# Loading x and u as 16 KB runs of 64 rows, and moving them to their partitions with VectorE transposes

### What does this kernel compute?

```python
def reference(x, adj, u):            # x, u: 8192 x 64 f32; adj: 8192 x 8192 f32
    keep = (u >= 0.1)
    x_drop = x * keep / (1.0 - 0.1)
    y = x + adj @ x_drop
    m = mean(y, axis=-1); v = var(y, axis=-1)
    return (y - m) / sqrt(v + 1e-5)
```

### What does the change do?

x and u are each loaded in 4 transfers of 512 KB, one to each group of 32 partitions, in runs of 16 KB (64 rows of 256 bytes), all of them into the third ring slot. VectorE then moves the data to the partitions that need it with two transposes each (`lanes`: reads and writes step over 128 elements, 512 bytes, from one element to the next). u goes to the last quarter of `adj_t`, which is not cleared any more and serves in the opening pass as it is; x goes to `x_sb`. GpSimd clears quarter 2 in VectorE's place. Only two of the eight comparisons of u come ahead of the x transposes; the other six stand in the first chunk after its third turn. The third slot's load waits for the x transposes in place of the comparisons, and so does the first masking.

```diff
--- before.py
+++ after.py
@@ -57,8 +57,8 @@
     adj_v = adj.rearrange("(g w p e) k -> g e p w k", w=CW, p=P, e=E)
 
 
-    x_k = x.rearrange("(c w p e) d -> c p w (e d)", w=CW, p=P, e=E)
-    u_k = u.rearrange("(c w p e) d -> c p w (e d)", w=CW, p=P, e=E)
+    x_rows = x.rearrange("(b a n) d -> a b (n d)", a=Q, b=B)
+    u_rows = u.rearrange("(b a n) d -> a b (n d)", a=Q, b=B)
 
     out_v = out.rearrange("(g w p e) d -> g p w (e d)", w=CW, p=P, e=E)
 
@@ -74,7 +74,9 @@
 
         adj_in = sb("adj_in", [P, RING * RH, KC])
         adj_t = sb("adj_t", [P, Q, BLOCKS * COLS])
-        u_in = adj_in[:, (RING - 1) * RH:(RING - 1) * RH + 2, :].rearrange("p n k -> p (n k)").rearrange("p (i f) -> p i f", f=PIECE)
+        u_in = adj_in[:, (RING - 1) * RH:(RING - 1) * RH + 2, :].rearrange("p n k -> p (n k)")
+        x_in = adj_in[:, (RING - 1) * RH + 2:RING * RH, :].rearrange("p n k -> p (n k)")
+        u_sb = adj_t[:, Q - 1, :]
         x_next = sb("x_next", [P, STEPS, PIECE])
         x_sb = sb("x_sb", [P, PIECES, PIECE])
         keep = sb("keep", [P, PIECES, PIECE], mybir.dt.float8e4)
@@ -94,7 +96,9 @@
         columns_loaded = {(n, a, i): sem(f"columns_loaded{n}_{a}_{i}")
                           for n in range(SPLIT, LC) for a in range(STEPS) for i in range(HALVES)}
         last_loaded = [sem(f"last_loaded{i}") for i in range(len(LAST_PIECES))]
-        x_loaded = [sem(f"x_loaded{i}") for i in range(PIECES)]
+        x_loaded = sem("x_loaded")
+        u_loaded = sem("u_loaded")
+        x_turned = sem("x_turned")
         x_kept = sem("x_kept")
         x_next_ready = [sem(f"x_next_ready{i}") for i in range(STEPS)]
         x_rep_by_act = [sem(f"x_rep_by_act{i}") for i in range(STEPS)]
@@ -156,9 +160,9 @@
                           halves_h(b).rearrange("p (w f) -> p w f", w=WH)).then_inc(last_stored[b], 16)
             eng.wait_ge(last_stored[b], 16)
 
-        def load_x(eng, i):
-            eng.dma_start(u_in[:, i, :].rearrange("p (w f) -> p w f", w=CW), u_k[i]).then_inc(x_loaded[i], 16)
-            eng.dma_start(x_sb[:, i, :].rearrange("p (w f) -> p w f", w=CW), x_k[i]).then_inc(x_loaded[i], 16)
+        def lanes(flat):
+
+            return flat.rearrange("p (b e d) -> p e d b", b=B, e=E)
 
         block = ctx.enter_context(nc.Block())
 
@@ -166,7 +170,7 @@
         def _(sp):
             def wait_free(m):
                 if m == RING - 1:
-                    sp.wait_ge(x_kept, PIECES)
+                    sp.wait_ge(x_turned, E)
                 if m >= RING:
                     n, i = divmod(m - RING, HALVES)
                     if n < SPLIT:
@@ -174,8 +178,10 @@
                     else:
                         sp.wait_ge(turned[i * E + 1], (n + 2) * HALVES)
 
-            for i in range(PIECES):
-                load_x(sp, i)
+            for a in range(Q):
+                sp.dma_start(u_in[a * B:(a + 1) * B], u_rows[a]).then_inc(u_loaded, 16)
+            for a in range(Q):
+                sp.dma_start(x_in[a * B:(a + 1) * B], x_rows[a]).then_inc(x_loaded, 16)
             for g in range(G):
                 for c in range(C):
                     if g * C + c >= SPLIT:
@@ -247,8 +253,7 @@
         @block.vector
         def _(dve):
             def mark_kept(i):
-                dve.wait_ge(x_loaded[i], 32)
-                nc.vector.tensor_scalar(keep[:, i, :], u_in[:, i, :], P_DROP, None, ALU.is_ge, saturate=False).then_inc(x_kept, 1)
+                nc.vector.tensor_scalar(keep[:, i, :], u_sb[:, i * PIECE:(i + 1) * PIECE], P_DROP, None, ALU.is_ge, saturate=False).then_inc(x_kept, 1)
 
             def turn(n, q, i):
 
@@ -258,6 +263,8 @@
                 else:
                     dve.wait_ge(columns_loaded[n, q // E, i], 16)
                 dve.wait_ge(quarter_used, n * Q + q + 1)
+                if n == 0 and q == Q - 1:
+                    dve.wait_ge(x_kept, PIECES)
                 if n < SPLIT:
                     src = adj_in[:, slot_rows(m), :].rearrange("p n (b k s e) -> p b e n k s", b=STEPS, s=B, e=E)[:, q // E, q % E]
                 else:
@@ -299,6 +306,9 @@
                 n = g * C + c
                 for turn_no, (q, i) in enumerate(TURN_ORDER if n < SPLIT else SPLIT_ORDER):
                     if turn_no == 3:
+                        if n == 0:
+                            for s in range(STEPS, PIECES):
+                                mark_kept(s)
                         if g > 0 and c == 1:
                             if g > 1:
                                 dve.wait_ge(out_stored, (g - 1) * 16)
@@ -315,11 +325,18 @@
                     turn(n, q, i)
 
             dve.sem_inc(h_ready, 2 * HALVES)
-            for q in range(Q):
+            for q in range(2):
                 nc.vector.memset(adj_t[:, q, :], 0.0).then_inc(turned[q], HALVES)
-            for i in range(PIECES):
+            dve.wait_ge(u_loaded, Q * 16)
+            for e in range(E):
+                nc.vector.transpose(lanes(u_sb)[:, e], lanes(u_in)[:, e]).then_inc(turned[Q - 1], 1)
+            dve.wait_ge(turned[Q - 1], E)
+            for i in range(STEPS):
                 mark_kept(i)
-            dve.wait_ge(x_kept, PIECES)
+            dve.wait_ge(x_loaded, Q * 16)
+            x_flat = x_sb[:, :, :].rearrange("p i f -> p (i f)")
+            for e in range(E):
+                nc.vector.transpose(lanes(x_flat)[:, e], lanes(x_in)[:, e]).then_inc(x_turned, 1)
             for g in range(G):
                 for c in range(C):
                     if g * C + c < LC:
@@ -431,7 +448,7 @@
         @block.gpsimd
         def _(pool):
             def drop(s):
-
+                pool.wait_ge(x_turned, E)
                 pool.wait_ge(x_kept, min(s, PIECES - 1) + 1)
                 if s >= STEPS:
                     pool.wait_ge(x_rep_by_act[s % STEPS], s // STEPS + 1)
@@ -470,6 +487,7 @@
 
             for i in range(STEPS):
                 nc.gpsimd.memset(x_rep[:, i, :, :], 0.0).then_inc(x_rep_by_pool[i], 1)
+            nc.gpsimd.memset(adj_t[:, 2, :], 0.0).then_inc(turned[2], HALVES)
             nc.gpsimd.memset(fold[:, :], 0.0).then_inc(const_step, 1)
             nc.gpsimd.memset(neg_half[:, :], -0.5).then_inc(const_step, 1)
             for s in range(STEPS):
```

### What did one profiled run look like?

The page is one execution under the profiler, slowest core; times in us unless marked ns, Lnnn a source line. Parts: engine busy times, 40 slices in busy tenths (PEclk is TensorE's granted clock), DMA queues, the critical chain, the costliest instruction groups (busy, mean ns, idle before and its releaser), DMA issues.

```text
span 681.0 us, 36257 instructions
## 1 busy us (share of the span) xinstructions
PE 540.5 (79%) x17024; PEld 430.5 (63%) x17024; DVE 608.3 (89%) x436; ACT 412.5 (61%) x671; POOL 149.6 (22%) x175
## 2 busy tenths in 40 slices
PE   6457779896779988796897877799687889779884
PEld 4345667675567765575676755677465677568773
DVE  7688888999889999899898998899988899889995
ACT  0707765675774655768556577567478566567860
POOL 2301111121411133112411114112141113111221
PEclk9868998798899877798988878989788998789998
DMA  8999999999999999999999999999999999999990
GB/s 249 416 421 423 421 421 423 422 421 422 423 422 421 421 423 423 421 422 422 421 423 422 423 421 421 423 422 413 416 422 422 422 422 421 423 384 413 400 359 22
DMA packets 49702, 274.98 MB, mean 404 GB/s; under 512 B 1616, under 2 KB 12368, under 8 KB 19984
## 3 DMA queue, kind: packets, MB, share of 16 engines
q1 hardware_dynamic: 48848, 272.77, 97.7%
q0 software_dynamic: 560, 1.84, 0.7%
q10 hardware_dynamic: 272, 0.13, 0.1%
HBM read 272.63 MB, written 2.10 MB: 403 GB/s over the span
## 4 chain that ended last, share of the span: by engine, by line
DMA 67%; DVE 16%; issue 10%; PE 3%; SPq 2%; DVEq 0%; POOLq 0%; POOL 0%; ACT 0%; ACTq 0%
DMA adj_in<-adj 67%; DVE adj_t L266 16%; PE acc L356 3%; SPq L160 1%; SPq L161 1%; DVEq L260 0%; DVE stats L286 0%; POOLq L65 0%; DVE h L279 0%; PE agg L380 0%; POOL rstd L453 0%; DVE mean_var L291 0%; SPq L186 0%; ACT sums L244 0%; DVE h L346 0%
## 5 line engine op out<-in xcount | busy, mean ns | idle before, releaser
L356 PE MATMUL acc<-adj_t,x_rep 32*64 32x256 f32 x16896 | 525.5, 407 | 133.1 <-DVE adj_t L266 120.6
L266 DVE STREAM_TRANSPOSE adj_t<-adj_in 128x2048 f32<-128x2048 f32 x248 | 550.3, 2283 | 61.0 <-DMA adj_in<-adj 46.8
L356 PEld LDWEIGHTS acc<-adj_t,x_rep 32*64 32x64 f32 x16896 | 415.6, 143 | 239.8 <-issue 154.9
L218 ACT ACTIVATE x_rep<-x_next 32x512 f32<-32x512 f32 (+1 forms) x640 | 402.1, 628 | 229.8 <-PE acc L356 220.3
L447 POOL COPY x_rep<-x_next 128x512 f32<-128x512 f32 x64 | 39.4, 615 | 332.9 <-PE acc L356 332.9
L439 POOL TENSOR_TENSOR x_next<-keep,x_sb 128x512 f32<-128x512 fp8e4 x64 | 70.8, 1107 | 170.5 <-ACT x_rep L218 152.3
L453 POOL TENSOR_TENSOR rstd<-var_eps,neg_half 128x4 f32<-128x4 f32 x16 | 16.3, 1026 | 21.1 <-DVE var_eps L296 21.1
L275 DVE STREAM_TRANSPOSE adj_t<-adj_in 128x2048 f32<-128x2048 f32 (+1 forms) x10 | 17.9, 1854 | 0.7 <-DMA adj_in<-adj 0.7
L319 DVE MEMSET adj_t<- 128x4096 f32 x4 | 13.9, 3472 | 4.2 <-issue 4.2
L380 PEld LDWEIGHTS agg<-fold,sums 128*128 128x128 f32 x128 | 14.9, 191 | 4.0 <-issue 2.7
L380 PE MATMUL agg<-fold,sums 128*128 128x64 f32 x128 | 16.0, 278 | 0.9 <-ACT sums L244 0.9
(11 more groups left out here) (12 smaller groups left out, 6.4 us busy)
## 6 DMA issues: line engine op xcount, KB each, us to landing
adj_in<-adj SPq DMA_DIRECT2D x58, 4096.0 KB, 16.8
adj_in<-adj SPq DMA_DIRECT2D x8, 2048.0 KB, 15.6
adj_in<-adj SPq DMA_DIRECT2D x6, 1024.0 KB, 14.9
adj_in<-u SPq DMA_DIRECT2D x8, 256.0 KB, 4.3
x_sb<-x SPq DMA_DIRECT2D x8, 256.0 KB, 5.4
adj_in<-adj SPq DMA_DIRECT2D x4, 512.0 KB, 11.0
out<-h POOLq DMA_DIRECT2D x7, 256.0 KB, 7.0
out<-h ACTq DMA_DIRECT2D x1, 128.0 KB, 1.9
```

What stands on the lines that cost most here:

```text
L218: last = nc.scalar.activation(to, at, COPY)
L266: nc.vector.transpose(dst[:, i], src).then_inc(turned[q], 1)
L356: return nc.tensor.matmul(acc[r][half * D:(half + 1) * D, 0:COLS], x_rep[part, step, (kq - r) % Q, col:col + D], moving[part], start=start ...
```

### How long did it take before?

| what | value |
|---|---|
| profiled execution: its time / its span | 683.07 us / 681.0 us |
| VectorE busy | 608.3 us (89%) |
| TensorE matmul busy | 540.5 us (79%) |
| ScalarE / GpSimd busy | 412.5 us (61%) / 149.6 us (22%) |
| DMA over the span | 274.98 MB, mean 404 GB/s |
| chain that ended last | DMA of adj 67%, transposes (L266) 16%, issue 10%, TensorE 3%, SyncE's issues of x and u 2% |
| one turn of 128 x 2048 (L266) | 2283 ns, 248 times |
| one memset of a quarter of adj_t (L319) | 3472 ns, 4 times |
| one comparison of u (L251) | 687 ns, 8 times |
| GpSimd memset of 128 x 2048 (L472) | 1804 ns, 2 times |

### What was expected?

The prediction took the DMA queue to bound the kernel; a 6.5 us earlier adj stream, with nothing given back by VectorE, was to give 684.9 - 6.5 = 678.4 us, range 675.5 to 682.5.

### What happened to the run time?

Change in run time: +0.72%.

The kernel became slower: 689.71 us (median of 8 runs, 687.75 to 691.97) against 684.61 us before (8 runs, 682.5 to 687.32). The ratio is 1.0072 with a 95% interval of 1.0045 to 1.0098, about 5 us. The profiled execution took 687.8 us with a span of 686.0 us, 5.0 us over the span before.

The account below looks back on a forecast made before the run.

Parts of the forecast that it names:

- The DMA stream bounds the kernel, and what moves its start moves the end by as much: Whole kernel: the DMA queue is the limit at 421 GB/s, so bringing adj forward at the start shifts the end equally.
- The 512-byte runs hold the load to 289 GB/s, and 16 KB runs bring it to the full rate: Opening load of x and u: 512-byte runs hold it to 289 GB/s; 16 KB runs would reach 421 GB/s.
- The gain is 6.5 us: Start-up: first adj half lands near 23 us, not 29.5, second near 33, not 39.4; all 6.5 us reach the end.
- the 2.5 to 3 us that stay: Start-up: of 9.5 us lost before the second adj half lands, this part is first latency and cannot be won.
- A transpose over 512-byte steps takes 2.28 us like a turn: VectorE's opening work: each of the four added transposes takes 2.28 us, 9.1 us in all.
- VectorE does not give the gain back; the third slot's load is issued in time, at 20 us: VectorE at the start: x is done about 20 us, so that load issues before the queue runs dry at 33.
- The strongest way to slower is a transpose of 9 us: Rival on VectorE: x turned near 47 us, queue idle from 33 to about 49, near 694 us; slower by over 1%: 0.04.
- The chances: Whole kernel: faster by over 1% 0.42, within 1% 0.54, slower by over 1% 0.04.

### Why was the prediction wrong?

The main cause: the change loads x and u by transfers that each cover 32 partitions, and transfers that stay within partitions 0 to 63 or 64 to 127 moved 210 to 223 GB/s, half of what those over all partitions move, even with 16 KB runs and all DMA engines busy. Since the kernel is bound by its DMA stream (421 GB/s at a share of 1.01 from 120 to 600 us), the 4.2 MB of x and u then delay every adj transfer behind them by 5 us, and the kernel ends 5 us later (ratio 1.0072; spans 681.0 and 686.0 us). With one transfer over all 128 partitions for each of x and u, runs still 16 KB, the load moved 416 to 429 GB/s and the kernel took 679.21 us, 0.9938 of the time before. That kernel leaves rows of x and u in the wrong partitions; none that puts them right and loads them at this rate was measured.

Point by point:

- *The DMA stream bounds the kernel, and what moves its start moves the end by as much.* Right, in both directions. The second adj half landed at 44.4 us in place of 39.4, and the span grew by the same 5.0 us. With the load over all partitions the bytes moved in the first 60 us rose from 371 x 60 = 22.3 MB to 404 x 60 = 24.2 MB, 4.7 us of the stream, and the span shrank by 3.9 us. That these two differ by 0.8 us says little, as the spans of that kernel's ten runs lie between 676.9 and 680.2 us.
- *The 512-byte runs hold the load to 289 GB/s, and 16 KB runs bring it to the full rate.* This is the step that failed. It took the length of the runs for the only thing that counted, and carried the 421 GB/s of the adj transfers, which cover 128 partitions, over to transfers that cover 32. The measured rate was 213 to 223 GB/s. That it is neither the run length nor the place in memory nor the number of partitions as such was shown one by one: 16 KB runs over 128 partitions 416 to 429 GB/s; runs side by side in memory to 32 partitions 210; 64 partitions of one half 210; 128 partitions in four transfers of 512 KB with 4 KB runs 371 to 413. The runs do not show that the border lies between partitions 63 and 64: no transfer over fewer than 128 partitions that reaches into both halves was run. The Trainium skill (SBUF — State Buffer, Door 1: The DMA port swizzle) states the rule: 0 to 31 and 0 to 63 reach the same 8 of 16 ports. Its figures for those 8 ports are 189 and 196 GB/s at 1 MiB and about 218 as a limit; the traces agree roughly, with 210 to 223. The other half of this step, that the 512-byte runs hold the load before to 289 GB/s, was not tested by itself: every kernel with longer runs also had fewer and larger transfers, 2 to 8 in place of 16.
- *The gain is 6.5 us.* Too large even at the full rate: 4.2 us by the ratio of the kernel that had that rate (its interval gives 2.9 to 5.6 us; the medians, 679.21 and 684.36 us, differ by 5.2). The forecast counted 12.6 MB as moved when the second adj half lands at 39.4 us, x, u and two halves. The windows show 345 GB/s x 39.4 us = 13.6 MB: a megabyte of the third half is already in, since transfers overlap. After the change it was 309 x 44.4 = 13.7 MB. With 13.6 MB, 32.3 us at 421 GB/s, the start had lost 7.1 us and not 9.5, and less the 2.5 to 3 us that stay, 4.1 to 4.6 us were to be had. The 2.5 us that stay are borne out: with the load over all partitions the first 34.9 us moved 391 GB/s x 34.9 us = 13.6 MB, 32.4 us at 421 GB/s.
- *A transpose over 512-byte steps takes 2.28 us like a turn.* Wrong, 4.19 us (2.29 us with contiguous reads and writes), but with the slow load it cost nothing that can be measured: VectorE waited for adj anyway, and with the transposes made contiguous the kernel took 688.59 us, 1.0061 of the time before (1.0036 to 1.0087), not to be told from the change.
- *VectorE does not give the gain back; the third slot's load is issued in time, at 20 us.* Right in the outcome, not in the time. The x transposes, on which that load waits, ended at 32.5 us, still 12 us before the second half landed. Even with the fast load, where they ended at 26.5 us, where VectorE was busy without a break from 20 to 40 us and the fourth turn started at 34.9 us, the DMA rate stayed at 418 to 423 GB/s. Shorter transposes together with the fast load were not run.
- *The strongest way to slower is a transpose of 9 us.* The wrong rival. The way it came out, a load at half rate, costs 4.2 MB / 0.213 = 19.7 us in place of the 14.5 us at 289 GB/s, 5.2 us, and was not weighed. The chances hid this: slower by over 1% had 0.04, and the measured 0.7% fell among the 0.54 for within 1%, which had been given with a gain just short of 1% in mind. What was missing is the question what kind of transfer the 421 GB/s were measured on.

### What carries over to other kernels?

Before a transfer is given the rate of another one in the trace, compare not only its run length but which partitions it writes: on this chip those to 32 partitions and to partitions 0 to 63 or 64 to 127 moved half as fast as those over all 128, and long runs did not make up for it. Split a load along the bytes of a partition, not along the partitions (four transfers over 128 partitions with 4 KB runs moved 371 to 413 GB/s), and check that the rows can still be brought to the partitions that need them, which no run here did. When a landing is used to size a start-up loss, multiply the window's GB/s by its length rather than count the transfers that have landed.

### What did the runs show of the hardware that was not expected?

- Transfers to 32 and to 64 partitions of one half moved the same 210 GB/s at a DMA share of 1.00, and issuing the two halves from two queues at once raised it only to 239 GB/s: each queue got half of the engines' time (50.2% and 49.6%).
- 512-byte runs over all 128 partitions (289 GB/s) beat 16 KB runs over 32 partitions (213 to 223 GB/s).
- A VectorE transpose of 128 x 2048 f32 took 4.19 us where both its reads and its writes step over 512 bytes, and 2.29 us where both are contiguous; the turns, which read every second element (8-byte steps) and write stretches of 32 contiguous elements, took 2.28 us. The Trainium skill (SBUF — State Buffer, Door 1: The DMA port swizzle) speaks of lines of 16 bytes whose crossing by each access costs; this fits, as 8-byte steps cost nothing here and 512-byte steps did, but no step in between was run, and reads and writes were not stepped one without the other.
